# Gate product ahead of the values' transposes, copies of levels 2 and 4 ahead of the values' silu

## The chip, the cores and the metric

The kernel runs on one core of a Trainium2 chip. The metric is the device time of one execution in microseconds; the median of the runs counts, and less is better.

## The reference

Three stages follow one another on x of 4 x 512 x 512: half a feed-forward, the attention, half a feed-forward. The change lies in the attention, a recurrence over 512 steps for each of 16 heads:

```python
q = short_conv(h @ Wq, cq); k = short_conv(h @ Wk, ck)
v = short_conv(h @ Wv, cv); w = l2norm(short_conv(h @ Ww, cv))
g = log_sigmoid(h @ Wf1 @ Wf2); beta = sigmoid(h @ Wb)
def step(Sk, Sv, q_t, k_t, v_t, w_t, g_t, b_t):
    gt = exp(g_t); bw = b_t * w_t
    Sk = Sk * gt + outer(k_t, bw)
    Sv = Sv * gt + outer(bw, v_t)
    a = softmax((q_t @ Sk) * SCALE)
    return a @ Sv
gate = h @ Wg1 @ Wg2 + bg2
o = o * rsqrt(mean(o * o) + EPS) * norm_w * sigmoid(gate)
x = x + o @ Wo
```

## The kernel before

The attention works through 64 units (4 batches x 16 heads), one in each turn of a software pipeline: turn `u` does the late part of unit `u` and the early part of unit `n = u + 1`. The recurrence is cut into chunks of 128 steps, and each chunk into levels 1 to 64 of halving blocks; the sources of a level are transposed by TensorE (`x1T` to `x64T`), copied out of PSUM by ScalarE (`xt1` to `xt64`) and used by `scores`. Every engine runs a fixed list of steps (`PE_EARLY`, `ACT_EARLY` and so on), and every step raises its engine's semaphore by one, so that a wait names a step by its place in the list. Eight PSUM banks are shared in turn: one holds `x1T`, `x4T` and `gate`, another `x16T` and `xbT`, a third `x2T` and `x32T`. A step that writes a bank waits until the last reader of the bank is done: the gate product for `xt4`, `xbT` for `xt16`, `x32T` for `xt2`. The four parts of `out_rows` lie between the transposes from turn 4 on.

Of the kernel before, what the change touches and what calls it, by code (L numbers as in the profile page):

```python
# [33 lines left out]
NH = 16  # L34
# [75 lines left out]
def ffn_phase(nc, first, x_in, x_out, w_t, wq_dram, ident, xn, loaded, stored, standing):  # L110

    with ExitStack() as ctx:  # L112
# [393 lines left out]
        def _(pe):  # L506
# [94 lines left out]
            down_tile(NB - 1, MT - 1)  # L601


PE_EARLY = "k w g q wT v x1T x2T kT A x4T x8T vT x16T x32T gate x64T xbT s0 s2 U0 U1 s4 s8 U2".split()
PE_LATE = "s16 skT s32 sst s64 sT aT a2_1 a2_2 a2_4 a2_8 a2_16 a2_32 a2_64 o onT".split()
ACT_EARLY = ("acc_k acc_w g we w acc_q xe x sq xt0 c2 h2 ke k h4 c4 acc_v qe q xt1 h8 c8 h16 h32 c16 c32 ve v h64 "
            "xt2 xt4 c64 h128 xt8 xt16 xt32 xt64 xtb s0 St0").split()
ACT_LATE = "sk sg e0 e1 e2 e3 aT osq".split()
DVE_EARLY = ("ck1 ck2 ck3 cw1 cw2 cw3 p2 cq1 ss cq2 p4 cq3 cv1 p8 p16 cv2 p32 cv3 kr p64 As at0 at1 at2 at3 "
            "am1 am2 vr p128 am4 am8 m2 St1 m4 am16 St2 m8 am32").split()  # L610
# [92 lines left out]
ACT_EDGE = "hT0 hR0 hT1 hR1 hT2 hR2 hT3 hR3 f1e f1 gs0 be0 gs1 be1 g1e g1".split()  # L703
# [6 lines left out]
def after(steps, name, u):  # L710
    return u * len(steps) + (len(steps) + steps.index(name) + 1)
# [6 lines left out]
def attention_phase(nc, x_in, x_out, a, ident, xn, loaded, stored, standing):  # L718

    with ExitStack() as ctx:  # L720
# [19 lines left out]
        res, sq, osq, unused = (standing[n] for n in "res sq osq unused".split())  # L740
        stats = sb("stats_a", [P, C, 6])
        mv = sb("mv_a", [P, C, 2])
        ve = sb("ve_a", [P, C])
# [4 lines left out]
        g1T = [sb(f"g1T{i}", [P, T]) for i in range(2)]  # L748
# [7 lines left out]
        w, k, v, q, g, sg = (sb(f"u_{n}", [P, T]) for n in "w k v q g sg".split())  # L756
# [31 lines left out]
        act_early, act_late, act_edge = sem("act_early"), sem("act_late"), sem("act_edge")  # L788
        dve_early, dve_late, dve_edge = sem("dve_early"), sem("dve_late"), sem("dve_edge")
# [43 lines left out]
        def _(sp):  # L833
            def load_slot(n, u):

                src = {"w": a["ww"], "k": a["wk"], "g": a["wf2"], "v": a["wv"], "q": a["wq"], "gate": a["wg2"]}[n]
                sp.wait_ge(pe_early, after(PE_EARLY, n, u - 1))
                sp.dma_start(slot[n][:, :], src[u % NH, :, :]).then_inc(slot_full[n], 16)
# [44 lines left out]
            for j, n in enumerate("kwqv"):  # L883
                sp.wait_ge(pe_early, after(PE_EARLY, n, UNITS - 1))
                sp.dma_start(wo_last[j][:, :], a["wo"][NH - C + j, :, :]).then_inc(wo_last_full, 16)
# [4 lines left out]
        def _(pool):  # L890
# [20 lines left out]
            def turn(u):  # L911
# [46 lines left out]
                if early:  # L958
                    if n == 0:
                        pool.wait_ge(loaded, 16 * (NB - 1 + C))  # L960
                    pool.wait_ge(act_early, after(ACT_EARLY, "w", n))
                    pool.wait_ge(pe_late, after(PE_LATE, "a2_1", u))
                    tt(paired(S[1], 1), sources(w, 1), target_ends(g, 1)).then_inc(pool_early, 1)
                    pool.wait_ge(act_early, after(ACT_EARLY, "x", n))
                    tt(sources(X, 1), sources(w, 1), target_ends(g, 1)).then_inc(pool_early, 1)
# [51 lines left out]
        def _(act):  # L1017
# [34 lines left out]
            def turn(u):  # L1052
                n = u + 1
# [9 lines left out]
                def silu_folded(dst, x):  # L1063

                    nc.scalar.activation(two_blocks(dst[:, 0:HALF]), even_chunks(acc[x]),
                                         ACT.Silu).then_inc(act_early, 1)
                    nc.scalar.activation(two_blocks(dst[:, HALF:T]), odd_in(acc[x]),
                                         ACT.Silu).then_inc(act_early, 1)

                def keep_decays(l):  # L1070

                    nc.scalar.activation(sources(D[l], l // 2), sources(D[l // 2], l // 2),  # L1072
                                         ACT.Copy).then_inc(act_early, 1)
# [5 lines left out]
                def pair_rows(l):  # L1079

                    nc.scalar.activation(XT[l][:, :, :].rearrange("p c n -> p (c n)"), bank[f"x{l}T"][:, 0:HALF],  # L1081
                                         ACT.Copy).then_inc(act_early, 1)
# [28 lines left out]
                if early:  # L1111
                    act.wait_ge(pe_early, after(PE_EARLY, "k", n))
                    if n == 0:
# [10 lines left out]
                if early:  # L1124
                    act.wait_ge(pe_early, after(PE_EARLY, "w", n))
                    first_tap("w")
# [3 lines left out]
                if early:  # L1130
                    act.wait_ge(pe_early, after(PE_EARLY, "g", n))
                    nc.scalar.activation(g[:, :], bank["g"][:, :], ACT.Sigmoid).then_inc(act_early, 1)
                    act.wait_ge(dve_early, after(DVE_EARLY, "cw3", n))
                    silu_folded(w, "w")
                    act.wait_ge(pe_early, after(PE_EARLY, "q", n))
                    first_tap("q")
# [40 lines left out]
                if early:  # L1177
                    act.wait_ge(pool_early, after(POOL_EARLY, "b16", n))
                    keep_sources(32)
                    act.wait_ge(dve_early, after(DVE_EARLY, "cv3", n))  # L1180
                    silu_folded(v, "v")
                    keep_decays(64)
                    act.wait_ge(pe_early, after(PE_EARLY, "x2T", n))
                    pair_rows(2)
                    act.wait_ge(pe_early, after(PE_EARLY, "x4T", n))
                    pair_rows(4)
                    act.wait_ge(pool_early, after(POOL_EARLY, "b32", n))
                    keep_sources(64)
                    act.wait_ge(act_early, after(ACT_EARLY, "h64", n))
                    act.wait_ge(dve_early, after(DVE_EARLY, "p64", n))  # L1190
                    keep_decays(128)
                    act.wait_ge(pe_early, after(PE_EARLY, "x8T", n))
                    pair_rows(8)
                    act.wait_ge(pe_early, after(PE_EARLY, "x16T", n))
                    pair_rows(16)
                    act.wait_ge(pe_early, after(PE_EARLY, "x32T", n))
                    pair_rows(32)
                    act.wait_ge(pe_early, after(PE_EARLY, "x64T", n))
                    pair_rows(64)
                    act.wait_ge(pe_early, after(PE_EARLY, "xbT", n))  # L1200
                    nc.scalar.activation(XTB[:, :, :].rearrange("p c n -> p (c n)"), bank["xbT"][:, 0:T - P],
                                         ACT.Copy).then_inc(act_early, 1)
                    act.wait_ge(pe_early, after(PE_EARLY, "s0", n))
                    nc.scalar.activation(level_one(s), level_one(bank["s0"]), ACT.Copy).then_inc(act_early, 1)
                    act.wait_ge(pe_early, after(PE_EARLY, "U0", n))
                    nc.scalar.activation(state[:, BLOCK[1] - 1, :], bank["U0"][:, 0:2 * P],
                                         ACT.Copy).then_inc(act_early, 1)
# [274 lines left out]
        def _(pe):  # L1482
# [60 lines left out]
            def turn(u):  # L1543
                n = u + 1
# [12 lines left out]
                def project_low(x, rows):  # L1557

                    pe.wait_ge(slot_full[x], (n + 1) * 16)
                    nc.tensor.matmul(bank[x][:, :], slot[x][:, :], rows[:, :], start=True,  # L1560
                                     stop=True).then_inc(pe_early, 1)
# [188 lines left out]
                if n == UNITS:  # L1750
                    last_rows(1, 0, 1, 2)
                if early:
                    pe.wait_ge(act_early, after(ACT_EARLY, "v", n))
                    transpose("vT", lambda c: ck_(v, c), pe_early)
                    pe.wait_ge(dve_early, after(DVE_EARLY, "As", n))
                    transpose_sources(16, pe_early)
                    pe.wait_ge(act_early, after(ACT_EARLY, "xt2", n))
                    transpose_sources(32, pe_early)
                    pe.wait_ge(act_early, after(ACT_EARLY, "xt4", n))
                    if n == 0:  # L1760
                        pe.wait_ge(act_edge, after(ACT_EDGE, "g1", 0))
                    project_low("gate", g1T[n // NH % 2])
                    pe.wait_ge(act_early, after(ACT_EARLY, "xt8", n))
                    transpose_sources(64, pe_early)
                    pe.wait_ge(act_early, after(ACT_EARLY, "xt16", n))
                    pe.wait_ge(pool_early, after(POOL_EARLY, "b64", n))
                    transpose("xbT", lambda c: ck_(X, c), pe_early, C - 1)
                    pe.wait_ge(dve_early, after(DVE_EARLY, "am1", n))
                    if u + 0 >= C:
                        pe.wait_ge(dve_out, u - C + 1)  # L1770
                    first_scores(pe_early)
# [82 lines left out]
```

## Time and profile before

| what | value |
| --- | --- |
| median of 3 runs | 2809.32 us (2806.68 to 2809.95) |
| profiled execution, its own time | 2808.98 us |
| its span | 2807.1 us |
| TensorE matmul (PE) busy | 2757.3 us, 98% |
| TensorE weight load (PEld) busy | 1933.3 us, 69% |
| VectorE (DVE) busy | 2229.9 us, 79% |
| ScalarE (ACT) busy | 1671.3 us, 60% |
| GpSimd (POOL) busy | 1425.0 us, 51% |
| mean granted clock of TensorE | 0.997 of full speed |

A busy time is the sum of an engine's instructions, and its share is of the span. Weight loads run beside matmuls. The ends of matmuls are modelled, so consecutive groups overlap; the distance between their starts is the time that they take.

### The profile page before, as it was taken

Reading aid. Unit: us, or ns where it says so; the run is one execution under the profiler, and the core shown is the slowest. Engines: PE = TensorE matmul, PEld = TensorE weight load, DVE = VectorE, ACT = ScalarE, POOL = GpSimd, SP = SyncE. Lnnn points to the kernel's source line nnn. Section 1 sums busy time; section 2 is a strip of 40 time slices with the busy share of each in tenths; the row PEclk is TensorE's granted clock in tenths of the full one; section 3 lists DMA queues with packets and bytes.
Section 4 is the critical chain, followed back from the end, with each engine's and each line's share of the span. In section 5 each row is a group of like instructions: output and inputs, shape, how many; then the busy total and the mean of one; then the engine's idle time right before and its main releaser. Section 6 shows DMA issues by size and latency. Waiting matters only on the chain. (4 is left out here: it accounts for less than half of the span.)

```text
span 2807.1 us, 43427 instructions
## 1 busy us (share of the span) xinstructions
PE 2757.3 (98%) x13814; PEld 1933.3 (69%) x13814; DVE 2229.9 (79%) x5777; ACT 1671.3 (60%) x3777; POOL 1425.0 (51%) x2122
## 2 busy tenths in 40 slices
PE   7999999999999999999999999999999999999999
PEld 5887566666666666666666666666666666666887
DVE  7554588988888899888888888888889888884543
ACT  5111677677777677776777677677677777760110
POOL 0200466666566666665666666656666666660000
PEclk9999999999999999999999999999999999999999
DMA  4500211111112111111121111111212111105000
GB/s 169 195 16 28 66 36 35 35 50 35 50 35 69 52 57 35 50 35 49 35 72 50 57 35 51 33 50 35 72 51 60 35 50 38 51 24 199 15 16 30
DMA packets 90932, 151.06 MB, mean 54 GB/s; under 512 B 9297, under 2 KB 30929, under 8 KB 90193
## 3 DMA queue, kind: packets, MB, share of 16 engines
q1 hardware_dynamic: 90704, 148.29, 16.8%
q8 instruction: 112, 1.84, 0.3%
q14 instruction: 116, 0.94, 0.1%
HBM read 127.02 MB, written 21.23 MB: 53 GB/s over the span
## 5 line engine op out<-in xcount | busy, mean ns | idle before, releaser
L1552 PE MATMUL ps<-hT,space 128*128 128x512 f32 x2048 | 996.1, 594 | 1.1 <-ACT hT L1023 1.1
L902 POOL TENSOR_TENSOR s<-s,tmp 128x256 f32<-128x256 f32 (+1 forms) x448 | 367.2, 820 | 302.7 <-DVE tmp L1219 281.4
L1552 PEld LDWEIGHTS ps<-hT,space 128*128 128x128 f32 x2048 | 345.9, 191 | 194.8 <-issue 167.6
L902 POOL TENSOR_TENSOR X<-S,D 128x256 f32<-128x256 f32 x384 | 275.9, 718 | 108.6 <-ACT S L1077 82.5
L1596 PEld LDWEIGHTS ps<-Y,S 128*128 128x128 f32 x1536 | 220.8, 191 | 151.3 <-issue 133.7
L333 ACT ACTIVATE sig<-up_ps 128x512 f32<-128x512 f32 x88 | 52.7, 599 | 406.7 <-PE up_ps L542 406.5
L542 PE MATMUL up_ps<-h_hi,wq 128*128 128x512 f32 x704 | 281.1, 399 | 2.2 <-DVE h_lo L404 2.1
L1584 PEld LDWEIGHTS ps<-AM,XT 128*128 128x128 f32 x1536 | 216.5, 191 | 94.6 <-issue 90.1
L902 POOL TENSOR_TENSOR Y<-aT,D 128x256 f32<-128x256 f32 x384 | 280.5, 752 | 0.0
L542 PE MATMUL up_ps<-h_lo,wq 128*128 128x512 f32 x704 | 278.3, 395 | 0.0
L902 POOL TENSOR_TENSOR A<-ident,dg 128x512 f32<-128x512 f32 x64 | 66.6, 1041 | 390.0 <-DVE space L1296 384.2
L1219 DVE TENSOR_TENSOR tmp<-ps,D 128x256 f32<-128x256 f32 (+1 forms) x448 | 197.4, 441 | 84.4 <-PE ps L1584 68.8
L1528 PE MATMUL ps<-space,og 128*128 128x512 f32 x480 | 245.4, 594 | 0.0
L1302 DVE COPY_PREDICATED A<-space,ps 128x256 f32<-128x256 int32 x448 | 236.1, 527 | 11.3 <-DVE A L1302 2.7
L447 DVE TENSOR_TENSOR hid<-up_ps,sig 128x512 f32<-128x512 f32 x88 | 60.9, 692 | 226.1 <-PE up_ps L542 226.1
L1596 PE MATMUL ps<-Y,S 128*128 128x128 f32 x1536 | 223.3, 275 | 1.1 <-POOL Y L902 1.1
L1584 PE MATMUL ps<-AM,XT 128*128 128x128 f32 x1536 | 223.5, 275 | 0.2
L1258 DVE SCALAR_TENSOR_TENSOR acc_k<-ps,space,acc_k 128x511 f32<-128x511 f32 (+2 forms) x192 | 143.2, 746 | 92.8 <-ACT acc_k L1060 90.6
L1565 PEld LDWEIGHTS ps<-ident,S 128*128 128x128 f32 x896 | 117.7, 141 | 132.0 <-issue 100.0
L1081 ACT ACTIVATE XT<-ps 128x256 f32<-128x256 f32 x448 | 156.2, 380 | 64.5 <-PE ps L1565 64.5
L1219 DVE TENSOR_TENSOR D<-D 128x256 f32<-128x256 f32 x384 | 185.4, 483 | 7.0 <-ACT D L1072 0.3
L295 POOL TENSOR_TENSOR ve<-mv,eps_t 128x4 f32<-128x4 f32 x8 | 1.6, 201 | 359.5 <-DVE mv L388 359.5
(187 smaller groups left out, 6383.2 us busy)
## 6 DMA issues: line engine op xcount, KB each, us to landing
space<-in_wk_dram SPq DMA_DIRECT2D x64, 256.0 KB, 2.6
space<-in_ww_dram SPq DMA_DIRECT2D x64, 256.0 KB, 2.6
space<-in_wq_dram SPq DMA_DIRECT2D x64, 256.0 KB, 2.7
space<-in_wv_dram SPq DMA_DIRECT2D x64, 256.0 KB, 2.7
space<-in_wo_dram SPq DMA_DIRECT2D x64, 256.0 KB, 3.2
wq_dram<-wq SPq DMA_DIRECT2D x3, 2816.0 KB, 19.4
space<-in_w_dram SPq DMA_DIRECT2D x8, 704.0 KB, 10.9
x_sb<-in_x_dram SPq DMA_DIRECT2D x4, 1024.0 KB, 5.4
```

Of the source, the lines that this page charges most:

```text
L447: nc.vector.tensor_tensor(hid[:, n % 2, :], up_ps[1][pair["tile", b, m]][:, :], sig[:, n % 2, :], ALU.mult).then_inc(hid_step, 1)
L542: last = nc.tensor.matmul(up_ps[which][pair["tile", b, m]][:, :], up[which][:, k, m * P:(m + 1) * P], part[b % 2][:, k, :], start=(k == 0 ...
L902: return nc.gpsimd.tensor_tensor(out, in0, in1, op)
L1081: nc.scalar.activation(XT[l][:, :, :].rearrange("p c n -> p (c n)"), bank[f"x{l}T"][:, 0:HALF], ACT.Copy).then_inc(act_early, 1)
L1219: return nc.vector.tensor_tensor(out, in0, in1, op)
L1258: nc.vector.scalar_tensor_tensor(acc[x][:, j:], bank[x][:, 0:T - j], per_head[:, n % NH, at:at + 1], acc[x][:, j:], ALU.mult, ALU.add).the ...
L1302: nc.vector.copy_predicated(targets(A2, l), by_target(mask[l], l).bitcast(INT32), by_target(bank[f"a2_{l}"], l)).then_inc(dve_late, 1)
L1528: mm = nc.tensor.matmul(into[:, :], ck_(og[:, (C * group + j) % (2 * C), :], c), wo[j][:, :], start=(j == 0), stop=(j == C - 1))
L1552: mm = nc.tensor.matmul(bank[x][:, :], ck_(slot[x], kk), hT[n // NH % 2][:, kk, :], start=(kk == 0), stop=(kk == KT - 1))
L1565: last = nc.tensor.transpose(ck_(bank[name], c), src(c), ident[:, :])
L1584: last = nc.tensor.matmul(pair_columns(bank[f"s{l}"], i), XT[l][:, i, :], pair_columns(AM[l], i), start=True, stop=True)
L1596: last = nc.tensor.matmul(pair_columns(bank[f"a2_{l}"], i), ck_(S[l], i), odd_targets(aT, i) if l == 1 else pair_columns(Y[l], i), start=T ...
```

## The change

On TensorE the gate product goes from behind the transposes of level 32 to ahead of the values' transposes. On ScalarE the copies `xt2` and `xt4` go ahead of the values' silu (`ve`, `v`) and of the decays `h64`. The two lists of steps follow.

```diff
@@ -601,10 +601,10 @@
             down_tile(NB - 1, MT - 1)
 
 
-PE_EARLY = "k w g q wT v x1T x2T kT A x4T x8T vT x16T x32T gate x64T xbT s0 s2 U0 U1 s4 s8 U2".split()
+PE_EARLY = "k w g q wT v x1T x2T kT A x4T x8T gate vT x16T x32T x64T xbT s0 s2 U0 U1 s4 s8 U2".split()
 PE_LATE = "s16 skT s32 sst s64 sT aT a2_1 a2_2 a2_4 a2_8 a2_16 a2_32 a2_64 o onT".split()
-ACT_EARLY = ("acc_k acc_w g we w acc_q xe x sq xt0 c2 h2 ke k h4 c4 acc_v qe q xt1 h8 c8 h16 h32 c16 c32 ve v h64 "
-            "xt2 xt4 c64 h128 xt8 xt16 xt32 xt64 xtb s0 St0").split()
+ACT_EARLY = ("acc_k acc_w g we w acc_q xe x sq xt0 c2 h2 ke k h4 c4 acc_v qe q xt1 h8 c8 h16 h32 c16 c32 xt2 xt4 ve v h64 "
+            "c64 h128 xt8 xt16 xt32 xt64 xtb s0 St0").split()
 ACT_LATE = "sk sg e0 e1 e2 e3 aT osq".split()
 DVE_EARLY = ("ck1 ck2 ck3 cw1 cw2 cw3 p2 cq1 ss cq2 p4 cq3 cv1 p8 p16 cv2 p32 cv3 kr p64 As at0 at1 at2 at3 "
             "am1 am2 vr p128 am4 am8 m2 St1 m4 am16 St2 m8 am32").split()
@@ -1177,13 +1177,13 @@
                 if early:
                     act.wait_ge(pool_early, after(POOL_EARLY, "b16", n))
                     keep_sources(32)
-                    act.wait_ge(dve_early, after(DVE_EARLY, "cv3", n))
-                    silu_folded(v, "v")
-                    keep_decays(64)
                     act.wait_ge(pe_early, after(PE_EARLY, "x2T", n))
                     pair_rows(2)
                     act.wait_ge(pe_early, after(PE_EARLY, "x4T", n))
                     pair_rows(4)
+                    act.wait_ge(dve_early, after(DVE_EARLY, "cv3", n))
+                    silu_folded(v, "v")
+                    keep_decays(64)
                     act.wait_ge(pool_early, after(POOL_EARLY, "b32", n))
                     keep_sources(64)
                     act.wait_ge(act_early, after(ACT_EARLY, "h64", n))
@@ -1750,16 +1750,16 @@
                 if n == UNITS:
                     last_rows(1, 0, 1, 2)
                 if early:
+                    pe.wait_ge(act_early, after(ACT_EARLY, "xt4", n))
+                    if n == 0:
+                        pe.wait_ge(act_edge, after(ACT_EDGE, "g1", 0))
+                    project_low("gate", g1T[n // NH % 2])
                     pe.wait_ge(act_early, after(ACT_EARLY, "v", n))
                     transpose("vT", lambda c: ck_(v, c), pe_early)
                     pe.wait_ge(dve_early, after(DVE_EARLY, "As", n))
                     transpose_sources(16, pe_early)
                     pe.wait_ge(act_early, after(ACT_EARLY, "xt2", n))
                     transpose_sources(32, pe_early)
-                    pe.wait_ge(act_early, after(ACT_EARLY, "xt4", n))
-                    if n == 0:
-                        pe.wait_ge(act_edge, after(ACT_EDGE, "g1", 0))
-                    project_low("gate", g1T[n // NH % 2])
                     pe.wait_ge(act_early, after(ACT_EARLY, "xt8", n))
                     transpose_sources(64, pe_early)
                     pe.wait_ge(act_early, after(ACT_EARLY, "xt16", n))
```

## Rows read from the trace of the kernel before

**Rows 1.** Timeline of TensorE at a turn's end: start, us, engine, line, operation, count.

```profile
1289.71 0.60 PE L1565 MATMUL ps<-ident,u_v 128*128 128x128 f32 x4
1290.14 0.60 PE L1565 MATMUL ps<-ident,S 128*128 128x128 f32 x4
1290.58 1.02 PE L1560 MATMUL ps<-g1T,space 128*128 128x512 f32 x2
1291.44 0.38 PE L1565 MATMUL ps<-ident,S 128*128 128x128 f32 x2
1291.66 0.49 PE L1565 MATMUL ps<-ident,X 128*128 128x128 f32 x3
```

**Rows 2.** Timeline of ScalarE, same stretch, same columns; idle before in brackets.

```profile
1290.56 0.66 ACT L1081 ACTIVATE XT<-ps 128x256 f32<-128x256 f32 x2 [0.43 <-PE ps L1565]
```

**Rows 3.** Tile `u_v`: ns min/median/max; last row, TensorE's waits: us, times.

```profile
L1565 PEld LDWEIGHTS ps<-ident,u_v x256: 138/140/143, 316.7 to 2503.9; 128*128 128x128 f32 x128
...
  PE ps L1565: 6.3, 5
```

## The prediction

> TensorE bounds the kernel where the change acts: in a steady turn its instructions start back to back, and ScalarE stands idle between its copies, waiting for TensorE. Any time in which TensorE waits is therefore added to the end, 64 times, once for each turn.
>
> Nothing is removed. The gate product (0.86 us, from 1290.58 to 1291.44) moves from behind the level-32 transposes to ahead of the values' transposes, so those of the values, 16 and 32 start 0.86 us later, while the level-64 transposes keep their place at 1291.44 [rows 1]. The transposes of X (xbT) share their bank with x16T and wait for ScalarE's copy xt16. Before, the gate product lay in that gap: x16T at 1290.14, its copy from 1290.56 to about 1290.95, xbT at 1291.66 [rows 1, 2]. Now x16T starts at 1291.00, its copy runs from 1291.42 to 1291.81, and a weight load of 0.14 us [rows 3] must follow it. Adding 0.05 us for the semaphore, an estimate from the 0.04 us between the modelled end of x16T (1290.52) and its copy's start, xbT starts near 1292.00 and not 1291.66: 0.34 us lost. I see nothing later in the turn that gives it back, so 64 turns lose about 22 us.
>
> Against it: values' transposes waited for the silu in 5 turns, 6.3 us in all [rows 3], presumably the first, which have no output rows to fill the gap; the gate product and the later silu leave perhaps 4 us of that saved. The copies of levels 2 and 4 come earlier, but in a steady turn nothing waited for them. Sum: 2809 + 22 - 4 = 2827; since the load may overlap in part, I take 2825.
>
> The strongest way to the other side: xt16 arrives in time after all, xbT does not wait, and the 6 us of early waits go, giving 2803 us.
>
> I predict 2825 us, with 2812 to 2833 as the range; faster 0.07, within 0.2% 0.11, slower 0.82.

## The result and the profile after

The change makes the kernel slower by half a per cent; all four runs after lie above all four before.

| | before | after |
| --- | --- | --- |
| median | 2808.64 us (4 runs, 2806.68 to 2809.95) | 2822.68 us (4 runs, 2822.3 to 2822.88) |
| ratio | | 1.0051, 95% interval 1.0037 to 1.0064 |
| profiled execution, its own time and span | 2808.98 and 2807.1 us | 2822.67 and 2820.8 us |

From the head of the page after, the span and the engines' busy times:

```profile
span 2820.8 us, 43427 instructions
...
PE 2768.0 (98%) x13814; PEld 1934.2 (69%) x13814; DVE 2229.1 (79%) x5777; ACT 1667.8 (59%) x3777; POOL 1424.8 (51%) x2122
```

The span is 13.7 us longer, and TensorE's busy time rises by 10.7 us although it executes the same 13814 instructions. Most of the loss is counted as work, since the modelled ends of matmuls reach over a short gap (in the lines below the six transposes of sources end at 1295.92 by the model, 0.04 us before the next ones start); it has to be read from the distance between starts. The Trainium skill, "Perfetto Trace Analysis", section Identifying the Most-Contended Engine, calls matmul busy time a poor measure of how close a kernel is to its limit, because matmuls are pipelined. In this trace the share is 98% before and after, so it does not show the loss; how far the kernel is from its limit was not measured.

A turn's end after the change, TensorE's timeline, the stretch that answers to [rows 1]:

```profile
1293.81 1.02 PE L1560 MATMUL ps<-g1T,space 128*128 128x512 f32 x2
1294.67 0.60 PE L1565 MATMUL ps<-ident,u_v 128*128 128x128 f32 x4
1295.10 0.82 PE L1565 MATMUL ps<-ident,S 128*128 128x128 f32 x6
1295.96 0.55 PE L1565 MATMUL ps<-ident,X 128*128 128x128 f32 x3
1296.34 0.61 PE L1578 MATMUL ps<-AM,XT 128*128 128x128 f32 x4
```

The line of the kernel before that followed those of [rows 1] in its timeline, the first scores:

```profile
1291.99 0.61 PE L1578 MATMUL ps<-AM,XT 128*128 128x128 f32 x4
```

ScalarE's copies in the turn after the change, answering to [rows 2], here those of levels 16, 32 and 64 in one line:

```profile
1295.52 0.94 ACT L1081 ACTIVATE XT<-ps 128x256 f32<-128x256 f32 x3 [1.27 <-PE ps L1565]
```

And the weight loads (PEld) of the transposes of sources and of X in the same turn:

```profile
1295.00 0.69 PEld L1565 LDWEIGHTS ps<-ident,S 128*128 128x128 f32 x6
1295.96 0.31 PEld L1565 LDWEIGHTS ps<-ident,X 128*128 128x128 f32 x3 [0.28 <-ACT XT L1081]
```

Before, the loads for X ran ahead: the first started at 1291.55, its matmul at 1291.66.

```profile
1291.55 0.36 PEld L1565 LDWEIGHTS ps<-ident,X 128*128 128x128 f32 x3
```

The gate product now starts first, and the transposes of levels 16, 32 and 64 follow one another from 1295.10. Six of them take 6 x 0.11 us, so that xbT, the transposes of X, could start at 1295.76; it starts at 1295.96. The copy xt16 starts at 1295.52 and, at 0.38 us, ends near 1295.90; the load for xbT follows at 1295.96, having waited 0.28 us. From the gate product to the first scores it is 1296.34 - 1293.81 = 2.53 us. Before it was 2.28 us from the values' transposes, which then stood first, to the same scores (1289.71 to 1291.99). A turn loses 0.25 us.

The weight loader's waits point to the cause, while TensorE's matmul queue has no row for it. Waiting instruction, then us in all, times and the longest; before:

```profile
PEld ps L1565 <- ACT XT L1081: 30.0, 124, 0.6
```

After:

```profile
PEld ps L1565 <- ACT XT L1081: 45.9, 169, 1.1
```

The loader waits 15.9 us more for copies into `XT`. That sum holds the loads of several transposes, some of which wait less than before, so its nearness to the loss is chance. The loads for X alone waited for a copy into `XT` once before (us, times), and in every unit after:

```profile
  ACT XT L1081: 0.2, 1
```

```profile
  ACT XT L1081: 20.7, 64
```

To set the turns apart from the rest of the kernel, one line is enough: the first scores (line 1578) come once in every turn, and "first and last start" of their loads gives the length of the loop from the first unit to the last, 63 turns. Before:

```profile
L1578 PEld LDWEIGHTS ps<-AM,XT x256: 190/192/192, 319.1 to 2506.2; 128*128 128x128 f32 x128
```

After:

```profile
L1578 PEld LDWEIGHTS ps<-AM,XT x256: 190/192/192, 317.3 to 2519.4; 128*128 128x128 f32 x128
```

The loop takes 2187.1 us before and 2202.1 us after: 15.0 us more. The span differs by 1.3 us less, because the parts outside the loop ran that much shorter in this execution. The first scores come 1.8 us earlier, and so do the first unit's transposes of the keys (309.33 against 311.12), which stand ahead of all that the change moved.

### The profile page after: what moved, and what is told of

Read it like the earlier page. It is cut to its first block and busy times, and to the rows that moved or that the text cites. A ratio compares the mean times of both kernels' runs of the same rounds, so it can differ in the third digit from the quotient of the medians.

```text
span 2820.8 us, 43427 instructions
## 1 busy us (share of the span) xinstructions
PE 2768.0 (98%) x13814; PEld 1934.2 (69%) x13814; DVE 2229.1 (79%) x5777; ACT 1667.8 (59%) x3777; POOL 1424.8 (51%) x2122
## 5 line engine op out<-in xcount | busy, mean ns | idle before, releaser
L1081 ACT ACTIVATE XT<-ps 128x256 f32<-128x256 f32 x448 | 149.6, 379 | 75.4 <-PE ps L1565 75.0
L1219 DVE TENSOR_TENSOR AM<-As,space 128x256 f32<-128x256 f32 x448 | 181.2, 416 | 0.0
```

Source lines behind the costliest of these rows:

```text
L1219: return nc.vector.tensor_tensor(out, in0, in1, op)
```

## Experiments

Three explanations stood. A: the gate product used to lie between the level-16 transposes and xbT, which share a PSUM bank, and covered the copy xt16; now xbT waits for it. B: the values' silu and the decays behind it, later on ScalarE, cost the time. C: something else in TensorE's new order, such as the later values' transposes, which VectorE's `kv` and the masks behind it wait for.

### ScalarE's part alone

The kernel before, with ScalarE's order changed and the gate product left in its place:

```diff
-ACT_EARLY = "... c16 c32 ve v h64 xt2 xt4 c64 ..."
+ACT_EARLY = "... c16 c32 xt2 xt4 ve v h64 c64 ..."
                     keep_sources(32)
-                    act.wait_ge(dve_early, after(DVE_EARLY, "cv3", n))
-                    silu_folded(v, "v")
-                    keep_decays(64)
                     act.wait_ge(pe_early, after(PE_EARLY, "x2T", n))
...
                     pair_rows(4)
+                    act.wait_ge(dve_early, after(DVE_EARLY, "cv3", n))
+                    silu_folded(v, "v")
+                    keep_decays(64)
```

> The kernel before with ScalarE's part of the change alone: the copies of levels 2 and 4 go ahead of the values' silu, and the gate product stays behind the transposes of level 32. Theory A, that the loss is TensorE's wait of xbT for the copy xt16, which the moved gate product no longer covers: the gate product again lies in that gap, so no loss; in the first turns GpSimd's last step on X sets xbT anyway; 2808 to 2810 us. Rival B, that the later silu and decays on ScalarE cause the loss: 2821 to 2824 us.

Measured: 2809.80 us against 2807.93 us for the kernel before (19 runs, taken with the experiments; their ratios go by it), ratio 1.0005 (0.9996 to 1.0015): no difference. TensorE's timeline, and then the loads of the first scores:

```profile
1290.80 1.02 PE L1560 MATMUL ps<-g1T,space 128*128 128x512 f32 x2
1291.66 0.38 PE L1565 MATMUL ps<-ident,S 128*128 128x128 f32 x2
1291.88 0.49 PE L1565 MATMUL ps<-ident,X 128*128 128x128 f32 x3
1292.20 0.61 PE L1578 MATMUL ps<-AM,XT 128*128 128x128 f32 x4
```

```profile
L1578 PEld LDWEIGHTS ps<-AM,XT x256: 190/192/192, 318.2 to 2506.4; 128*128 128x128 f32 x128
```

From the gate product on, the starts lie 0.86, 0.22 and 0.32 us apart, within 0.01 us as in the kernel before [rows 1]. The loop takes 2188.2 us, 1.1 us more than before; that lies in a single early turn, and from the sixth unit on every turn is as long as before to 0.01 us. B falls.

### TensorE's part alone

The kernel before, with the gate product moved and ScalarE's order left:

```diff
-PE_EARLY = "... x4T x8T vT x16T x32T gate x64T xbT ..."
+PE_EARLY = "... x4T x8T gate vT x16T x32T x64T xbT ..."
                 if early:
+                    pe.wait_ge(act_early, after(ACT_EARLY, "xt4", n))
+                    if n == 0:
+                        pe.wait_ge(act_edge, after(ACT_EDGE, "g1", 0))
+                    project_low("gate", g1T[n // NH % 2])
                     pe.wait_ge(act_early, after(ACT_EARLY, "v", n))
...
                     transpose_sources(32, pe_early)
-                    pe.wait_ge(act_early, after(ACT_EARLY, "xt4", n))
-                    if n == 0:
-                        pe.wait_ge(act_edge, after(ACT_EDGE, "g1", 0))
-                    project_low("gate", g1T[n // NH % 2])
```

> The kernel before with TensorE's part of the change alone: the gate product goes ahead of the values' transposes, ScalarE's order stays. In a steady turn xt4 ends at 1289.3 us and the gate product starts at 1289.7, so it does not wait. Theory A (xbT waits for xt16): the whole loss is here, 0.25 us in each of 59 turns, 2821 to 2825 us. Rival B (ScalarE's order): 2808 to 2811 us.

Measured: 2825.46 us, just above the range named, ratio 1.0060 (1.0045 to 1.0075). Timeline of TensorE, and the loads of the first scores:

```profile
1296.10 0.82 PE L1565 MATMUL ps<-ident,S 128*128 128x128 f32 x6
1296.96 0.55 PE L1565 MATMUL ps<-ident,X 128*128 128x128 f32 x3
1297.34 0.61 PE L1578 MATMUL ps<-AM,XT 128*128 128x128 f32 x4
```

```profile
L1578 PEld LDWEIGHTS ps<-AM,XT x256: 190/192/192, 317.9 to 2520.4; 128*128 128x128 f32 x128
```

Again 0.86 us from the first transposes of level 16 to xbT and 0.38 us from there to the scores, and a loop of 2202.5 us. The whole loss lies in TensorE's part. Whether ScalarE's part takes a little of it back is not settled: the four runs here (2824.05 to 2826.55 us) all lie above the four of the whole change (2822.30 to 2822.88), but the two ratios' intervals overlap and the loops differ by 0.4 us.

### Level 16 in a bank of its own

The changed kernel, every engine's order kept. The level-16 transposes go to the bank of `q`, `kT` and `onT`, idle at that moment; the wait for xt16 moves from xbT to onT:

```diff
-            "aT gate x1T x4T a2_8", "A xbT sT a2_4 s8 x16T a2_16 s32", "s0 skT out a2_1 U1",
+            "aT gate x1T x4T a2_8", "A xbT sT a2_4 s8 a2_16 s32", "s0 skT out a2_1 U1",
...
-            "k wT o g a2_32 U0", "q kT onT"
+            "k wT o g a2_32 U0", "q kT x16T onT"
...
-                    pe.wait_ge(act_early, after(ACT_EARLY, "xt16", n))
                     pe.wait_ge(pool_early, after(POOL_EARLY, "b64", n))
                     transpose("xbT", lambda c: ck_(X, c), pe_early, C - 1)
...
                 if late:
+                    if early:
+                        pe.wait_ge(act_early, after(ACT_EARLY, "xt16", n))
                     pe.wait_ge(dve_late, after(DVE_LATE, "on", u))
                     transpose("onT", lambda c: on[:, c, :], pe_late)
```

> The changed kernel with every engine's order kept, but the level-16 transposes go to the PSUM bank of q, kT and onT, which lies idle there. xbT then need not wait for xt16; onT waits for it instead, 0.8 us later, when it is done. Theory A: x64T and xbT start back to back again, the 0.20 us between them and the time of 16 us of the weight loader's waits are gone, 2808 to 2811 us. Rival C, that the loss comes from the later transposes of the values (VectorE's kv, its masks and scores behind them), or any other effect of the new order: 2821 to 2824 us, since the order is the same.

Measured: 2808.62 us, ratio to the kernel before 1.0002 (0.9993 to 1.0012). Timeline of TensorE, and the loads of the first scores:

```profile
1289.71 1.02 PE L1560 MATMUL ps<-g1T,space 128*128 128x512 f32 x2
1290.57 0.60 PE L1565 MATMUL ps<-ident,u_v 128*128 128x128 f32 x4
1291.00 0.82 PE L1565 MATMUL ps<-ident,S 128*128 128x128 f32 x6
1291.66 0.49 PE L1565 MATMUL ps<-ident,X 128*128 128x128 f32 x3
1291.98 0.61 PE L1578 MATMUL ps<-AM,XT 128*128 128x128 f32 x4
```

```profile
L1578 PEld LDWEIGHTS ps<-AM,XT x256: 190/192/192, 319.5 to 2506.1; 128*128 128x128 f32 x128
```

Same order as after the change, but xbT follows the six transposes after 0.66 us and not 0.86 us, and the scores come 2.27 us after the gate product. The loop takes 2186.6 us: all 15.0 us are back. The profiled execution was the longest of its ten, 2812.38 us, by time outside the loop. The loader's waits for copies into `XT` fall from 45.9 to 23.7 us, and none is left on the loads for X. C falls, since the values' transposes are as late as in the changed kernel.

### Level 16 right before xbT

The changed kernel with the cost made larger: the level-16 transposes go behind those of levels 32 and 64, and ScalarE copies in the new order:

```diff
-PE_EARLY = "... x8T gate vT x16T x32T x64T xbT ..."
+PE_EARLY = "... x8T gate vT x32T x64T x16T xbT ..."
-ACT_EARLY = "... xt8 xt16 xt32 xt64 xtb s0 St0"
+ACT_EARLY = "... xt8 xt32 xt64 xt16 xtb s0 St0"
...
                     transpose("vT", lambda c: ck_(v, c), pe_early)
-                    pe.wait_ge(dve_early, after(DVE_EARLY, "As", n))
-                    transpose_sources(16, pe_early)
...
                     transpose_sources(64, pe_early)
+                    pe.wait_ge(dve_early, after(DVE_EARLY, "As", n))
+                    transpose_sources(16, pe_early)
                     pe.wait_ge(act_early, after(ACT_EARLY, "xt16", n))
```

> The changed kernel with the level-16 transposes moved behind those of levels 32 and 64, right before xbT; ScalarE copies levels 32, 64, 16 in that order. Theory A: xt16 starts at 1296.07 on the changed kernel's clock (two copies of 0.28 us lie before it) and ends at 1296.46, so that xbT starts 0.76 us late where the changed kernel loses 0.20; with the 0.05 us behind it 0.81 us in each of 59 to 63 turns, 48 to 52 us over the kernel before, 2856 to 2862 us. A rival in which the shared bank does not set xbT's start: under 2830 us.

Measured: 2855.48 us in a single run, so without an interval, and just under the range named. Timeline of TensorE, and the loads of the first scores:

```profile
1308.49 0.82 PE L1565 MATMUL ps<-ident,S 128*128 128x128 f32 x6
1309.90 0.55 PE L1565 MATMUL ps<-ident,X 128*128 128x128 f32 x3 [0.59 <-ACT XT L1081]
1310.29 0.61 PE L1578 MATMUL ps<-AM,XT 128*128 128x128 f32 x4
```

```profile
L1578 PEld LDWEIGHTS ps<-AM,XT x256: 190/192/192, 318.1 to 2552.6; 128*128 128x128 f32 x128
```

xbT starts 1.41 us after the first of the six transposes, 0.75 us later than back to back (0.76 was expected), and now the gap is long enough for the matmul queue to show it as a wait for `XT`. The loop takes 2234.5 us, 47.4 us more than before; over 59 turns that is 0.80 us each, where 0.81 was expected.

## Why the prediction was right about the wait, and wrong about its price and the first turns

The prediction said 2825 us, in a range of 2812 to 2833. Its sum was 2809 + 22 - 4 = 2827, with 2 us taken off because the weight load might overlap in part. The measured time is 2822.7 us.

**The cause was right.** The transposes of the level-16 sources (`x16T`) and those of X (`xbT`) write the same PSUM bank, and ScalarE copies the first out of it (`xt16`) before the second may start. The prediction said that the gate product had filled the gap of that copy, and that with it moved ahead TensorE waits for the copy in every turn of the loop. That is the main cause of the loss: the transposes of X start 0.20 us late in a turn, 0.86 us after those of level 16 where 0.66 us would do. With the order of the changed kernel kept and the level-16 transposes alone put into another bank, the kernel takes 2808.62 us, a ratio of 1.0002 (0.9993 to 1.0012) to the kernel before. The first scores, the first products with the transposed sources, come once in a turn. From those of the first unit to those of the last of the 64 it is 2187.1 us before, 2202.1 us after and 2186.6 us with the other bank. With only the gate product moved it is 2202.5 us, with only ScalarE's copies moved 2188.2 us. And with the level-16 transposes moved right before those of X, so that nothing covers the copy, the loop grows by 47.4 us in place of 15.0. The Trainium skill, "Perfetto Trace Analysis", section Optimization Strategy, says that the same gap repeated on the engine that should be full can mean too little SBUF or PSUM for the next tile. Here the repeated gap, 0.20 us in a turn, came from two steps put into one bank: another bank lay idle at that moment, and using it closed the gap.

**That nothing gives it back was right.** The prediction saw nothing later in a turn to take up the loss. From the first scores of the sixth unit to those of the last, 58 turns, the loop grew by 14.7 us (488.60 to 2505.93 before, 487.09 to 2519.16 after), which is 0.254 us a turn.

**The price of one wait was wrong: 0.34 us forecast, 0.254 us measured.** The prediction let a whole weight load of 0.14 us follow the copy before `xbT` could begin. In the turn shown after the change the load did start where it was placed, 2.15 us behind the start of the gate product, but the first matmul started at the same moment, 1295.96. All that the load cost lies behind that start: from there to the first scores it is 0.38 us, where it had been 0.33 us. The lengths of the matmuls, whose ends are modelled, show the same. The transposes of X in the steady turns, three in each (ns, smallest, median, largest), before:

```profile
L1565 PE MATMUL ps<-ident,X x171: 272/273/273, 522.6 to 2471.5; 128*128 128x128 f32 x171
```

After:

```profile
L1565 PE MATMUL ps<-ident,X x171: 272/273/328, 521.3 to 2484.5; 128*128 128x128 f32 x171
```

The longest, the first of each three, is 328 ns instead of 273: 0.055 us in place of 0.14. With the 0.20 us by which `xbT` starts late that makes 0.255 us, against 0.254 measured. The Trainium skill, "TensorE: Matmul & The Clock Gate", section Architectural detail: the array is 16× 32×32, not 1× 128×128, says that a matmul can begin before its weight load is complete; this trace agrees, with both at 1295.96.

**The number of turns was wrong by five.** The forecast counted 64. In the second to the fifth unit `xbT` waited already before the change, for GpSimd's last step on X, so the copy costs nothing there. The first unit gained and lost nothing either: from its transposes of the keys (`u_k`) to its first scores it is 8.12 us before (311.12 to 319.24) and after (309.33 to 317.45). So 59 turns pay: 59 x 0.254 = 15.0 us, which is the growth of the loop.

**The 4 us of saved waits were wrong: nothing was saved.** The prediction took the five waits of the values' transposes, 6.3 us, to shrink once the gate product came first. They went, but TensorE now waits in front of the gate product instead. TensorE's waits after (L1560 is the gate product; us in all, times, longest):

```profile
PE ps L1560 <- ACT XT L1081: 7.3, 5, 2.2
...
PE ps L1565 <- POOL X L902: 3.4, 4, 0.8
```

7.3 us for the copy of level 4 replace the 6.3 us, and the wait of `xbT` for GpSimd's steps on X rises from 1.6 to 3.4 us. One such turn shows why, TensorE's timeline before:

```profile
349.31 0.66 PE L1565 MATMUL ps<-ident,u_v 128*128 128x128 f32 x4 [1.34 <-ACT u_v L1067]
...
352.33 0.52 PE L1565 MATMUL ps<-ident,X 128*128 128x128 f32 x3 [0.40 <-POOL X L902]
352.69 0.61 PE L1578 MATMUL ps<-AM,XT 128*128 128x128 f32 x4
```

After:

```profile
347.45 1.13 PE L1560 MATMUL ps<-g1T,space 128*128 128x512 f32 x2 [1.27 <-ACT XT L1081]
...
350.54 0.52 PE L1565 MATMUL ps<-ident,X 128*128 128x128 f32 x3 [0.84 <-POOL X L902]
350.89 0.61 PE L1578 MATMUL ps<-AM,XT 128*128 128x128 f32 x4
```

In both, `xbT` waits for X, by 0.40 us before and 0.84 us after. What TensorE gains ahead of it is only waited out there. From the first scores of the first unit to those of the fifth it is 135.08 us before (319.24 to 454.32) and 135.11 us after (317.45 to 452.56).

So the sum as measured is 15.0 us in the loop and no saving. The forecast of 18 us net, set down as 16, was too high by the weight load (64 x 0.086 us = 5.5 us) and the five turns (1.3 us), and too low by the saving of 4 us that did not come. That 2825 lies only 2.3 us from the measured time is in part luck, as these errors went opposite ways. What outside the loop accounts for the last 1 us between 15.0 and the 14.0 us of the medians is open; it is within the scatter of the runs.

## What to carry to other kernels

When an instruction is moved on the busiest engine, look at what its old place covered: the question is not only what the moved instruction waits for, but which two neighbours now meet that share a buffer and used to be kept apart. Write the distance that the pair needs from start to start (first transposes, semaphore, copy, semaphore) beside the one that the new order leaves; here 0.86 us stood against 0.66 us, where the old order had left 1.52 us. Where another bank is idle at that moment, the pair can be separated by place and not by time: with the level-16 transposes in the idle bank the kernel took 2808.62 us, and the whole loss was back.

## What the runs showed of the hardware

A transpose whose weight load had waited for a semaphore started together with the load (1295.96) and ran 328 ns instead of 273, so that a 0.14 us load that could not run ahead cost 0.055 us. And a gap of 0.20 us between the starts on TensorE was not to be seen as a wait in its matmul queue, as the modelled ends left 0.04 us of it, but only in the weight loader's (0.28 us a turn). With the copy covered by nothing the gap was 0.75 us, and the matmul queue showed 0.59 us of it.
